# A wait moved behind the filler step in a scan loop, and finer filler steps on ScalarE and TensorE

## The diff under test

The path's wait for `placed` stands behind the filler step now, straight ahead of the scan. ScalarE's steps for the weights handle 128 columns each (they were 256 where there were that many), and so does TensorE's subtraction. The 17 products of a row sum, which took four pairs in a row, are spread over nine pairs, at most two in each, and they and the counting products leave out the pairs in which a weight tile is transposed. In the feed-forward block's second tile a gate, an evacuation and a GpSimd split come earlier.

```diff
@@ path, VectorE
         for done in range(skipped, SLOTS):
             chunk, q = divmod(done, CH)
             rho = BODY - 1 - done % BODY
-            if done % 2 == 0:
-                dve.wait_ge(placed, done // 2)
             if q in count_rows(chunk):
                 counts(chunk - 1, COUNT_ROWS.index(q))
             fill.vector(dve, CHUNKS_ + chunk, 2 * q)
 ...
+            if done % 2 == 0:
+                dve.wait_ge(placed, done // 2)
             dve.wait_ge(row_done, done)
@@ path, TensorE
-            for j in range((n * 17 + 3) // 4, ((n + 1) * 17 + 3) // 4):
+            for j in range(n * (1 + CW) // steps, (n + 1) * (1 + CW) // steps):
-                k, n = divmod(chunk * (CH // 2) + pair - 2, NCH * CH // 2)
-                if 0 < k < ITER and n < 4:
-                    sum_body(k - 1, n)
+                now = chunk * (CH // 2) + pair
+                for k, pairs in SUM_PAIRS.items():
+                    if now in pairs:
+                        sum_body(k - 1, pairs.index(now), len(pairs))
@@ Weights, ScalarE
-            for half in range(2):
-                if self.sizing(w, half) == now:
-                    first, last = half * 2, min(half * 2 + 2, k)
-                    at = slice(first * P, last * P)
+            for i in range(k):
+                if self.sizing(w, i) == now:
+                    at = slice(i * P, (i + 1) * P)
-            part, half = divmod(now - self.splitting(w), 2)
+            part, i = divmod(now - self.splitting(w), k)
@@ new
+TURNS = {Weights.turning(w, i) for w in range(len(UNITS)) for i in range(UNITS[w][3])}
+def between_turns(first, n):
+    return [p for p in range(first, first + 40) if p + CHUNKS_ * (CH // 2) not in TURNS][:n]
+SUM_PAIRS = {k: range(16 * k + 2, 16 * k + 6) if k in (16, ITER - 1) else between_turns(16 * k + 2, 9)
+             for k in range(1, ITER)}
@@ feed_forward
-ORDERS[1] = "m h0 h1 h2 h3 h4 g0 h5 h6 g1 h7 E Z X0 X1 X2 X3 X4 g2 X5 X6 X7".split()
+ORDERS[1] = "m h0 h1 h2 h3 h4 g0 h5 h6 g1 h7 E g2 Z X0 X1 X2 X3 X4 X5 X6 X7".split()
+            if n == 1:
+                xt_evac(2, 2)
             high(n - 1, qh, h_steps, h_turned, hhi)
```

More of the change, by code:

```diff
@@ L938, in count, with sum_body @@
             return product
-        def sum_body(k, n):
+        def sum_body(k, n, steps):
             rows = BODY if k else BODY - skipped
@@ L946, in sum_body @@
                 pe.wait_ge(body_kept, k)
-            for j in range((n * 17 + 3) // 4, ((n + 1) * 17 + 3) // 4):
+            for j in range(n * (1 + CW) // steps, (n + 1) * (1 + CW) // steps):
                 last = nc.tensor.matmul(sums[:, 0:rows], c["ident"][0:PD, 0:PD], X[:, k % 2, 0:rows, j],
                                         start=(j == 0), stop=(j == CW))
-            if n == 3:
+            if n == steps - 1:
                 last.then_inc(body_summed, 1)
@@ L963, in _ @@
                 fill.tensor(pe, CHUNKS_ + chunk, pair)
-                k, n = divmod(chunk * (CH // 2) + pair - 2, NCH * CH // 2)
-                if 0 < k < ITER and n < 4:
-                    sum_body(k - 1, n)
[L967 to L971, removed]
+                now = chunk * (CH // 2) + pair
+                for k, pairs in SUM_PAIRS.items():
+                    if now in pairs:
+                        sum_body(k - 1, pairs.index(now), len(pairs))
+                for t, pairs in COUNT_PAIRS.items():
+                    if now in pairs:
+                        step = pairs.index(now)
+                        if step == 0:
+                            pe.wait_ge(body_kept, (SLOTS - t * P) // BODY)
                         last = count(t, 2 * step, 2 * step + 2)
@@ L998, in _ @@
                 fill.scalar(act, CHUNKS_ + chunk, pair)
-                k, n = divmod(chunk * (CH // 2) + pair - 2, NCH * CH // 2)
-                if 0 < k < ITER and n == 4:
+                for k, pairs in SUM_PAIRS.items():
+                    if pairs[-1] + 1 != chunk * (CH // 2) + pair:
+                        continue
                     rows = BODY if k > 1 else BODY - skipped
@@ L1213, in sizing, with turning @@
     @staticmethod
[L1214 to L1220, removed]
+    def sizing(w, i):
+        return pair_of(first_place(quotients_at(w) + pieces(w) // UNITS[w][3] * (i + 1) - 1)) + 1
+    @staticmethod
+    def turning(w, i):
         each = pieces(w) // UNITS[w][3]
@@ L1309, in second_half @@
         if step == 0:
-            if i * width in (0, 2 * P):
-                dve.wait_ge(self.raised[n], g * 2 + (2 if i else 1))
+            if i * width % P == 0:
+                dve.wait_ge(self.raised[n], before + i * width // P + 1)
             nc.vector.scalar_tensor_tensor(q["a"][:, at], q["m"][:, at], MAGIC, q["a"][:, at], ALU.max, ALU.add)
@@ L1325, in scalar @@
             n, g, before, k = self.of(w)
-            each = pieces(w) // k
-            for half in range(2):
-                if self.sizing(w, half) == now:
-                    first, last = half * 2, min(half * 2 + 2, k)
-                    at = slice(first * P, last * P)
-                    act.wait_ge(self.normal[n], self.done(w) + each * last)
+            for i in range(k):
+                if self.sizing(w, i) == now:
+                    at = slice(i * P, (i + 1) * P)
+                    act.wait_ge(self.normal[n], self.done(w) + pieces(w) // k * (i + 1))
                     nc.scalar.activation(self.q[n]["m"][:, at], self.q[n]["a"][:, at], ACT.Abs,
                                          scale=2.0 ** 22).then_inc(self.raised[n], 1)
-            part, half = divmod(now - self.splitting(w), 2)
-            first, last = half * 2, min(half * 2 + 2, k)
+            part, i = divmod(now - self.splitting(w), k)
             if part == 0:
                 act.wait_ge(self.turned[n], before + k)
-                nc.scalar.activation(self.to(w, 0, first, last), self.pt[n][:, first:last, :],
+                nc.scalar.activation(self.to(w, 0, i, i + 1), self.pt[n][:, i:i + 1, :],
                                      ACT.Copy).then_inc(self.hi[n], 1)
             if part == 2:
-                act.wait_ge(self.low[n], g * 2 + 2)
-                nc.scalar.activation(self.to(w, 1, first, last), self.pt[n][:, first:last, :],
+                act.wait_ge(self.low[n], before + k)
+                nc.scalar.activation(self.to(w, 1, i, i + 1), self.pt[n][:, i:i + 1, :],
                                      ACT.Copy).then_inc(self.kept[n], 1)
@@ L1352, in tensor @@
                     if g:
-                        pe.wait_ge(self.kept[n], 2 * g)
+                        pe.wait_ge(self.kept[n], before)
                     self.nc.tensor.matmul(self.pt[n][:, i, :], self.scaled[n][:, i * P:(i + 1) * P],
@@ L1356, in tensor @@
                                           stop=(i == k - 1)).then_inc(self.turned[n], 1)
-            part, half = divmod(now - self.splitting(w), 2)
+            part, i = divmod(now - self.splitting(w), k)
             if part == 1:
[L1359 to L1362, removed]
+                pe.wait_ge(self.hi[n], before + k)
+                self.nc.tensor.matmul(self.pt[n][:, i:i + 1, :], self.c["minus_ident"][:, :],
+                                      self.to(w, 0, i, i + 1), start=False, stop=True,
                                       skip_group_check=True).then_inc(self.low[n], 1)
+TURNS = {Weights.turning(w, i) for w in range(len(UNITS)) for i in range(UNITS[w][3])}
[3 more added lines that the diff above has]
+             for k in range(1, ITER)}
+COUNT_PAIRS = {1: range(264, 280)}
+for _t in (3, 2):
+    COUNT_PAIRS[_t] = between_turns(SUM_PAIRS[(SLOTS - _t * P) // BODY][-1] + 3, 16)
 def feed_forward(nc, es, block, x, ctx_in, out, c, counts, wgu, wd, p_t, p_al, early):
@@ L1502, in turn @@
                 split_ctx(0)
+                split_ctx(1)
                 return
@@ L1505, in turn @@
                 low(n + 1, qx, xhi, xlo)
-            if n == 1:
-                split_ctx(1)
             if inside(n, 3):
@@ L1618, in turn @@
             if inside(n, 1):
-                xt_evac(n + 1, t + 1)
+                if n > 1:
+                    xt_evac(n + 1, t + 1)
             else:
```

## The program it belongs to

```python
# per batch: dynamic time warping between ctx (small) and layernorm(x) (large)
D = sqrt(max(aa + bb - 2 * a @ b.T, 0))                       # 512 x 512 distances
r[i, j] = D[i, j] + min(up, left, diag)                       # forward recurrence
choice = argmin([R[i-1, j-1], R[i-1, j], R[i, j-1]])          # walked back from the last cell
x = x + zeros.at[j_idx].add(ctx[i_idx])                       # align along the path
# then a feed-forward block whose operands are rounded to FP4 in blocks of 16
q = GRID[searchsorted(MID, abs(w / scale))] * sign(w) * scale
x = x + fp4_linear(silu(fp4_linear(ln(x), w_gate)) * fp4_linear(ln(x), w_up), w_down)
```

## Where the time went without the edit

| what | value |
|---|---|
| median of 3 runs | 777.83 us |
| profiled execution | 777.27 us, its span 775.5 us |
| busy VectorE (DVE) / TensorE (PE) / ScalarE (ACT) | 689.1 (89%) / 578.2 (75%) / 369.3 us (48%) |
| path scans, line 917, 636 of them | first starts at 341.0 us, last at 545.5 us |
| last filler step on VectorE, line 1319 | starts at 533.4 us |
| granted TensorE clock, 100 to 550 us | 0.50 |

### Its profile

The page is one execution under the profiler, slowest core; times in us unless marked ns, Lnnn a source line. Parts: engine busy times, 40 slices in busy tenths (PEclk is TensorE's granted clock), DMA queues, the critical chain, the costliest instruction groups (busy, mean ns, idle before and its releaser), DMA issues. The chain is left out here.

```text
span 775.5 us, 13739 instructions; the slowest of 8 cores (772.5 to 775.5 us)
## 1 busy us (share of the span) xinstructions
PE 578.2 (75%) x3402; PEld 332.7 (43%) x3402; DVE 689.1 (89%) x4102; ACT 369.3 (48%) x1198; POOL 92.1 (12%) x112
## 2 busy tenths in 40 slices
PE   3874777777777777756555756666698799999998
PEld 2433444444444444433333434343243345455555
DVE  5788999999999999999999998989668988998493
ACT  3573555555555556665554554554132323433243
POOL 3430000000000000000000000000053534412111
PEclk9995555555555555555555555555599999999999
DMA  8122111111111111130000000000200000000000
GB/s 257 55 68 56 23 38 25 36 26 37 25 36 25 37 25 37 25 111 11 15 25 14 16 13 27 11 2 1 68 28 0 14 27 2 27 15 14 14 15 28
DMA packets 55613, 25.78 MB, mean 33 GB/s; under 512 B 44660, under 2 KB 45428, under 8 KB 55536
## 3 DMA queue, kind: packets, MB, share of 16 engines
q1 hardware_dynamic: 55536, 24.90, 12.8%
HBM read 19.66 MB, written 5.23 MB: 32 GB/s over the span
## 5 line engine op out<-in xcount | busy, mean ns | idle before, releaser
L658 PE MATMUL edge<-f_R,shift_back 64*64 64x2 f32 x632 | 117.3, 253 | 82.8 <-DVE f_R L602 81.8
L658 PEld LDWEIGHTS edge<-f_R,shift_back 64*64 64x64 f32 x632 | 90.0, 202 | 148.7 <-DVE f_R L602 148.7
L706 ACT ACTIVATE f_u<-edge,big_edge 64x2 f32<-64x2 f32 x316 | 81.5, 258 | 131.2 <-PE edge L658 128.9
L917 DVE TENSOR_TENSOR_SCAN b_N<-codes,b_N 64x33 f16<-64x33 f16 x636 | 136.4, 214 | 3.3 <-ACT codes L991 0.5
L1845 PE MATMUL m_gu<-wgu,m_xT 128*128 128x512 f16 (+1 forms) x576 | 123.0, 370 | 8.3 <-DVE m_h L1725 4.7
L991 ACT ACTIVATE codes<-edge,last_edge 64x2 f16<-64x2 f32 x316 | 83.2, 263 | 96.2 <-PE edge L961 93.0
L961 PE MATMUL edge<-b_N,shift_on 64*64 64x2 f16 x316 | 65.9, 209 | 77.2 <-DVE b_N L917 72.5
L602 DVE TENSOR_TENSOR_SCAN f_R<-f_u,f_Dr 64x17 f32<-64x17 f32 x636 | 111.6, 176 | 1.5 <-issue 0.2
L594 DVE TENSOR_TENSOR f_u<-f_R 64x16 f32<-64x16 f32 x636 | 102.3, 161 | 1.5 <-PEq L167 0.9
L961 PEld LDWEIGHTS edge<-b_N,shift_on 64*64 64x64 f16 x316 | 39.4, 125 | 113.9 <-DVE b_N L917 111.8
L1845 PEld LDWEIGHTS m_gu<-wgu,m_xT 128*128 128x128 f16 x576 | 56.2, 100 | 67.8 <-DVE m_h L1725 5.7
(11 more groups left out here) (194 smaller groups left out, 1068.8 us busy)
## 6 DMA issues: line engine op xcount, KB each, us to landing
p_raw<-in_L_ffn_w_gate_dram SPq DMA_DIRECT2D x11, 256.0 KB, 2.8
p_raw<-in_L_ffn_w_up_dram SPq DMA_DIRECT2D x11, 256.0 KB, 2.7
f_Dr<-table SPq DMA_DIRECT2D x160, 16.0 KB, 1.8
d_xin<-in_x_dram SPq DMA_DIRECT2D x4, 512.0 KB, 8.0
table<-d_s SPq DMA_DIRECT2D x8, 256.0 KB, 2.0
p_raw<-in_L_ffn_w_down_dram SPq DMA_DIRECT2D x8, 256.0 KB, 2.6
m_craw<-in_ctx_dram SPq DMA_DIRECT2D x2, 1024.0 KB, 7.3
m_xin<-in_x_dram SPq DMA_DIRECT2D x8, 256.0 KB, 3.4
```

The costliest lines, as they stand in the source:

```text
L658: nc.tensor.matmul(edge[:, (s // 2) % 2, 0:2], c["shift_back"][:, :], R[:, r - 1:r + 1, CW], start=True, stop=True).then_inc(shifted, 1)
L706: nc.scalar.activation(u[:, at:at + 2, 0], edge[:, (s // 2) % 2, 0:2], ACT.Identity, bias=c["big_edge"][0:PD, 0:1]).then_inc(placed, 1)
L917: nc.vector.tensor_tensor_scan(N[:, rho, 0:1 + 2 * CW], codes.halves(SLOTS - 1 - done), N[:, (rho + 1) % BODY, 0:1 + 2 * CW], 1.0, ALU.is_ ...
```

## Timing with the edit

The kernel now needs 0.78% less time.

The kernel takes 771.91 us instead of 777.5 (medians of six runs each, beside one another): ratio 0.9922, interval 0.9911 to 0.9933. That is faster by about 6 us, a third of the 17 that were forecast, and lies near the upper end of the range (749 to 772). The ratio leaves out one of the six runs after (801.54 us), in which the cores of one die showed a granted clock of 0.63 to 0.64 where those of the other showed 0.67.

A forecast was written before the change was run, and what follows sets the result against it. The path back was taken to be paced by a loop through VectorE, TensorE and ScalarE, not by VectorE's 93% busy time. Pairs falling from 0.643 to 0.585 us, 300 x 0.058 = 17 us, gave 760.5 us, range 749 to 772.

The forecast's parts named there:

- the 17 that were forecast: Path back, stretch with fillers: 300 pairs each 0.058 us cheaper, 17 us, all on the path that sets the end.
- a loop of 1.21 us for two pairs: Path back, VectorE-TensorE-ScalarE: 1.21 us per two pairs, 0.14 of it filler; moved wait leaves 1.07, 0.535 a pair.
- 0.585 us a pair: Path back: pair's cost after the change, from 0.643; read from seven scans in 1.95 us where fillers had run out.
- the allowance the prediction made: Path back: the pair was taken at 0.585 us where the seven scans without fillers gave 0.58.
- the way in which the kernel would end slower: Even scans: two waits cost an issue fillers don't hide; pair 0.643 to about 0.655 us, time 781 us; chance slower 0.07.
- the queueing: Path back: edges wait behind longer ScalarE steps, sum products, transposes, so a pair averages 0.643 us, above the loop's 0.605.
- the feed-forward reordering: Feed-forward block, which waits for the path: its reordering was counted as nothing.

## Review

### Why the prediction was wrong: right loop, wrong price of a pair

**The main cause.** Going back along the path, VectorE runs one scan per row, two rows to a pair; the scan of a pair's first (even) row also waits for the edge, the values that TensorE shifts and ScalarE places for it. Moving that wait behind the filler step, the piece of other work that VectorE does between two scans, took the filler out of the loop VectorE, TensorE, ScalarE, VectorE. But it put two waits on the scan, and the second got an instruction of its own (an `EVENT_SEMAPHORE`, the waiting instruction) 318 times instead of 23, which starts 0.064 us ahead of each such scan. So the even rows that had come late came down from 0.44 us after the row before to 0.32, and the ones that had been on time went up from 0.25 to 0.32: 0.367 to 0.334 us in the mean. Into odd rows the mean rose from 0.277 to 0.288. With that one move in the kernel before, the path took 200.4 us instead of 204.5 and the kernel 774.06 instead of 778.07; the whole change gives 198.4, and 771.91 where the kernel before took 777.5 beside it. With the same wait put ahead of the odd scans as well, where it had already been met, the path became 15.7 us longer.

**What bounds the path: right.** The prediction read a loop of 1.21 us for two pairs, with 0.14 of filler in it, and 1.07 without. In the changed kernel the filler starts before the edge is there, and VectorE sat idle at a scan for ScalarE only seven times, as its waits in the kernel after say:

```profile
DVE b_N L917 <- ACT codes L992: 2.4, 7, 0.9
```

Where that happens the scan starts 0.032 us after ScalarE's end. From a pair's first scan to ScalarE's end it is 1.04 us, so the loop over two pairs would allow about 0.536 us a pair (1.04 + 0.03, halved). The loop was right as far as it went; it stopped being what holds the path.

**What a pair costs then: wrong, the term that was mis-sized.** The prediction took 0.585 us a pair from seven scans of the kernel before with no filler between them; measured are 0.334 + 0.288 = 0.622 us. Over 297 pairs the 0.037 us between them are the 11 us by which the forecast gain of 17 missed the 6. The stretch it read, between 536.4 and 538.4 us, held no counting step (VectorE's share of counting the path's cells). One comes in every fourth pair, and the step across it takes 0.334 us in the mean, where the median odd step without one takes 0.260: 74 x 0.074 = 5.5 us. Late scans, the means above the medians, add 297 x 0.014 = 4.2 us into even rows and 224 x 0.013 = 2.9 into odd ones without a counting step. That makes 12.6 us, less 297 x 0.005 for the allowance the prediction made: 11.1 us. These shares are sums over the steps of one trace; no run took the counting steps out.

**The price of the second wait: in the forecast by luck.** The steps of that stretch alternate between 0.25 and 0.32 us, and a mean of 0.29 hid both. With no filler ahead to carry the edge's wait, three of the 23 waiting instructions of the kernel before stand in it:

```profile
L916 DVEq EVENT_SEMAPHORE  x3: 21/21/21, 536.9 to 538.1; - x3
```

So the 0.585 held the waiting instruction's 0.064 us without the prediction knowing of it. Where the prediction did speak of it, as the way in which the kernel would end slower, it put the pair at 0.655 us instead of 0.643; no run shows that step of 0.012. The instruction came and costs 0.064 us in each pair, and the pair still fell to 0.622, since the late even rows gave back more than that.

**The rest.** The finer ScalarE steps and the spread row sums were expected to take part of the queueing away; without the moved wait, together with the reordered feed-forward block, they shorten the path by 1.3 us. That the feed-forward reordering counts for nothing held: from the last scan's start to the end the eight cores took 229.1 to 230.1 us before and 229.8 to 230.3 after.

**What hides the price.** The waiting instruction is no group on the page of the profile and its record lasts 21 ns; only the steps from scan to scan, by row, show 0.064. The Trainium skill ("Perfetto Trace Analysis", section "Identifying Dependency Chains") says that an instruction that waits on multiple engines may have EventSemaphore instructions with the additional wait conditions inserted ahead of it. By that page one could be expected here, where the scan waits for ScalarE and for VectorE's own row before, and the trace agrees: 318 in the changed kernel, 23 before, 636 with a wait ahead of every scan.

What the path takes with no such instruction, both waits joined in one, was not tried. The loop's 0.536 us says what it could not fall below.

### What to carry to other kernels

Before a wait is moved to an instruction that has one already, count the waits: here the second became an instruction of its own, and in a loop of 0.3 us steps its 0.064 us are a fifth of one. Which wait it carries was decided by the order in which they are named; with the edge's wait on it, the path was 2.7 us shorter. Read a pair's price step by step and over a whole cycle of the schedule (eight rows here, with the counting step); the mean of a short quiet stretch gave 0.58 us where the changed path took 0.622.

### What the runs showed that was not expected

- A second wait costs 0.063 us in this chain of dependent VectorE scans even where it had been met a scan earlier: the median step into an odd row went from 0.261 to 0.324 us. Where the longer counting step (0.26 us) stood ahead of the scan in a filler's place (0.19), it cost nothing: 0.335 us with it and without.
- The order of two waits in the program decides which of them is on the instruction and which ahead of it. With the edge's wait on the instruction ahead, the scan followed ScalarE's end by 0.10 us; with it on the scan, by 0.03 where the edge came last.
- Into odd rows, whose waits did not change, the median step went from 0.254 us to 0.260 as soon as the wait was moved. It is the record of the even row's scan, right behind its waiting instruction, that is longer (0.221 us instead of 0.214); the pause behind it stayed at 0.04. What makes it longer is open.
